# Linear attention's last two tiles: the gating, the state copy, the turned outputs and the sums in another order

**Trace summary.** How to read it: one execution, slowest core, us unless ns; L and a number is a source line. 1 busy time by engine, 2 the same in 40 slices (tenths; PEclk the granted TensorE clock), 3 DMA queues, 4 the chain that set the end, 5 groups by cost and what they waited for, 6 DMA issues and landing times. The chain is left out here.

```text
span 653.8 us, 11670 instructions; the slowest of 8 cores (644.7 to 653.8 us)
## 1 busy us (share of the span) xinstructions
PE 569.1 (87%) x4477; PEld 357.8 (55%) x4477; DVE 501.3 (77%) x743; ACT 347.9 (53%) x507; POOL 295.7 (45%) x228
## 2 busy tenths in 40 slices
PE   0699789999999999999699998876369699889996
PEld 0577435777777776775265554444145466534443
DVE  5799971789898778784379999997987779877313
ACT  1734243889876768773255455453283623245772
POOL 0353282333332333200587788775247999910000
PEclk9999989999999999999899999996769889989999
DMA  8499065699999999994367655543296222020000
GB/s 245 158 250 301 2 157 149 214 292 317 323 295 334 318 305 326 318 285 147 102 169 226 186 176 146 147 142 117 84 299 227 88 83 80 3 66 1 5 2 33
DMA packets 43917, 116.32 MB, mean 178 GB/s; under 512 B 7763, under 2 KB 8531, under 8 KB 39376
## 3 DMA queue, kind: packets, MB, share of 16 engines
q1 hardware_dynamic: 33936, 89.66, 43.0%
q0 software_dynamic: 8960, 25.67, 13.8%
q10 hardware_dynamic: 960, 0.18, 0.2%
HBM read 99.23 MB, written 19.43 MB: 181 GB/s over the span
## 5 line engine op out<-in xcount | busy, mean ns | idle before, releaser
L700 POOL DMA_INDIRECT ex_xg<-rows_scratch,m_tokens x64 | 72.1, 1127 | 129.3 <-PE bank L851 107.6
L790 DVE SCALAR_TENSOR_TENSOR ex_wl<-m_ex_stage,ex_wh 128x2048 f16<-128x2048 f32 x32 | 73.7, 2302 | 21.9 <-ACT ex_wh L721 21.9
L64 PE MATMUL bank<-ex_xT,ex_wh 128*128 128x256 f16 x256 | 69.8, 273 | 0.8 <-DVE ex_wl L790 0.8
L66 PE MATMUL bank<-ex_xT,ex_wl 128*128 128x256 f16 x256 | 69.8, 273 | 0.0
L65 PE MATMUL bank<-ex_xT,ex_wh 128*128 128x256 f16 x256 | 69.8, 273 | 0.0
L1042 POOL DMA_INDIRECT la_parts<-y_scratch,m_slots x48 | 61.4, 1278 | 12.0 <-issue 11.6
L721 ACT ACTIVATE ex_wh<-m_ex_stage 128x2048 f16<-128x2048 f32 x32 | 60.9, 1904 | 5.2 <-PEq L259 5.2
L1819 DVE TENSOR_REDUCE m_mx<-bank 128x1 f32<-128x512 f32 (+2 forms) x96 | 49.0, 551 | 12.4 <-PE bank L1936 9.5
L1799 ACT ACTIVATE m_stage<-bank 128x1024 f32<-128x1024 f32 (+3 forms) x64 | 41.0, 651 | 19.9 <-PE bank L1956 12.6
L64 PE MATMUL bank<-ex_wh,ex_hh 128*128 128x512 f16 x128 | 48.5, 379 | 0.1
L65 PE MATMUL bank<-ex_wl,ex_hh 128*128 128x512 f16 x128 | 48.5, 379 | 0.0
(11 more groups left out here) (304 smaller groups left out, 1546.3 us busy)
## 6 DMA issues: line engine op xcount, KB each, us to landing
m_ex_stage<-in_WE SPq DMA_DIRECT2D x34, 1024.0 KB, 10.9
y_scratch<-ex_y SPq DMA_DIRECT2D x32, 512.0 KB, 9.5
m_x<-in_x SPq DMA_DIRECT2D x16, 256.0 KB, 3.5
la_side<-in_w1T SPq DMA_DIRECT2D x8, 512.0 KB, 6.1
la_side<-in_w2T SPq DMA_DIRECT2D x8, 512.0 KB, 6.6
m_stage<-in_w1T SPq DMA_DIRECT2D x4, 1024.0 KB, 12.3
m_stage<-in_w2T SPq DMA_DIRECT2D x4, 1024.0 KB, 11.5
rows_scratch<-ln_xt SPq DMA_DIRECT2D x8, 256.0 KB, 2.1
```

The costliest lines, as they stand in the source:

```text
L64: pe.matmul(out, w_hi, x_hi, start=start, stop=False, **kw)
L66: return pe.matmul(out, w_lo, x_hi, start=False, stop=stop, **kw)
L700: pool.indirect_dma_start(xg[:, t % XR, :], None, m.rows_dram, bass.IndirectOffsetOnAxis(ap=m.tokens[:, at:at + 1], axis=0), **bound).then ...
L790: dve.scalar_tensor_tensor(wl[:, i % WR, :], stage[:, i % SR, :], WS, wh[:, i % WR, :], ALU.mult, ALU.subtract).then_inc(w_lo, 1)
```

**Starting point.**

| quantity | value |
|---|---|
| time, median of 3 runs | 658.4 us (655.85 to 659.65) |
| the profiled execution's own time | 655.63 us |
| its span on its slowest core (core 1) | 653.8 us |
| spans of the 8 cores | 644.7 to 653.8 us |
| TensorE busy | 569.1 us, 87% |
| VectorE busy | 501.3 us, 77% |
| ScalarE busy | 347.9 us, 53% |
| GpSimd busy | 295.7 us, 45% |
| mean granted TensorE clock, core 1 | 0.954 |

**Task.**

```python
xn = _layernorm(x, axis=-1)
kv = jnp.einsum('bhncd,bhnce->bhnde', kc, vc)
scum = jnp.cumsum(kv, axis=2)
zcum = jnp.cumsum(kc.sum(axis=3), axis=2)
num = jnp.einsum('bhncd,bhnde->bhnce', qc, scum)
den = jnp.einsum('bhncd,bhnd->bhnc', qc, zcum)[..., None] + 1e-06
out = gc * (num / den)                     # gc: sigmoid gate
s = out @ ow + ob
...
acc = acc + g[:, None] * h                 # mixture: K = 6 experts for each token
g = _silu(shared + moe_out)
x = x + s * g
xn = _layernorm(x, axis=-1)                # next layer
```

**Patch.** In the last iteration ScalarE copies the second chunk's state ahead of making the high halves of tile 6. VectorE sums only three of the six expert rows of tile 6 before it gates that tile, and the other three behind the gating; tile 6's silu comes behind the last division. Tile 7's sums, which were spread in three portions between other steps, all come behind its low halves. TensorE turns tile 7's outputs between the two halves of tile 6's projection. The arithmetic is the same.

```diff
--- before.py
+++ after.py
@@ -1128,9 +1128,11 @@
                 act.activation(qT[:, :, :], m.bank[:, QT_BANK, :].rearrange("p (c t) -> p c t", c=DC),
                                ACT.Copy).then_inc(qT_sb, 1)
                 state(j, 0)
-                if j:
+                if j and j + 1 < NB:
                     high(j - 1)
                 state(j, 1)
+                if j + 1 == NB:
+                    high(j - 1)
                 if j:
                     tanh_of(j - 1)
                 if j + 1 < NB:
@@ -1257,6 +1259,8 @@
                     bias_qk(j + 1)
                 if j:
                     gate(j - 1)
+                if last:
+                    combine(j - 1, range(K // 2, K))
                 if not last:
                     cosines(j + 1)
                 if j:
@@ -1264,27 +1268,26 @@
                 if not last:
                     turn(j + 1)
                     bias_v(j + 1)
-                if j:
-                    silu_of(j - 1)
+                    if j:
+                        silu_of(j - 1)
                 divide(j)
                 if not last:
                     map_qk(j + 1)
                     if j:
                         bias_o(j - 1)
-                    combine(j)
+                    combine(j, range(K if j < NB - 2 else K // 2))
                     if j >= 3:
                         moments_of(j - 3)
-            combine(NB - 1, range(0, 2))
+            silu_of(NB - 2)
+            moments_of(NB - 4)
+            gate(NB - 1)
             bias_o(NB - 2)
-            gate(NB - 1)
-            combine(NB - 1, range(2, 3))
             low(NB - 1)
-            combine(NB - 1, range(3, K))
-            moments_of(NB - 4)
+            combine(NB - 1)
+            bias_o(NB - 1)
+            moments_of(NB - 3)
             silu_of(NB - 1)
-            bias_o(NB - 1)
             add_x(NB - 1)
-            moments_of(NB - 3)
             dve.wait_ge(side_used, SIDES)
             dve.tensor_reduce(m.magnitude[:, :], sums[:, :, :], AX.X, ALU.add)
             moments_of(NB - 2)
@@ -1343,16 +1346,17 @@
                     mm = pe.transpose(m.bank[:, QT_BANK, c * P:(c + 1) * P], ao[:, c * P:(c + 1) * P], m.ident[:, :])
                 mm.then_inc(ao_mm, 1)
 
-            def project_out(j):
+            def project_out(j, ks=range(DC)):
                 pe.wait_ge(ao_lo, j + 1)
 
                 pe.wait_ge(qk_biased, min(j + 3, NB))
                 if j:
                     pe.wait_ge(o_biased, j)
-                for k in range(DC):
+                for k in ks:
                     mm = split_product(pe, m.bank[:, OUT, :], aoh[:, j % 2, k, :], aol[:, j % 2, k, :],
                                        weight(4, 0)[:, k, :], weight(4, 1)[:, k, :], k == 0, k == DC - 1)
-                mm.then_inc(o_mm, 1)
+                if DC - 1 in ks:
+                    mm.then_inc(o_mm, 1)
 
             project(0, (2,))
             for j in range(NB):
@@ -1375,9 +1379,11 @@
                 pe.wait_ge(qT_sb, j + 1)
                 outputs(j, 0)
                 outputs(j, 1)
-                if j:
+                if j and j + 1 < NB:
                     project_out(j - 1)
+            project_out(NB - 2, range(0, DC // 2))
             turn_outputs(NB - 1)
+            project_out(NB - 2, range(DC // 2, DC))
             project_out(NB - 1)
```

**Forecast.** VectorE was taken to bind the end of linear attention; an earlier division and tile 7 gating, partly given back by the last sums, end the block at 465.4 instead of 467.4 us: 1.6 us likeliest, 656.8 us, range 653.8 to 659.8.

**After the run.** The edit hardly moved the run time (-0.41%).

The changed kernel takes 655.04 us as a median, against 658.03 us for the kernel before in the same comparison; the ratio is 0.9959 with a 95% interval of 0.9941 to 0.9976, so 0.41% or about 2.7 us faster, and between 1.6 and 3.9 us.

What follows compares the result with a forecast made beforehand.

Steps and rivals of the forecast that it cites:

- VectorE binds and that its waits are what there is to win: End of linear attention: VectorE's last moments at 467.23 us close the block; the change removes no work.
- the division would end 2.8 us earlier: Last division on VectorE: ends near 449.4 us instead of 452.2, and without the 0.73 us wait.
- the three sums behind the gating at 3.3 us and the low halves at 0.9: VectorE after gating tile 6: three sums 3.3 us, low halves 0.9 us, then the division 1.25 us.
- the gating within the sums and the state copy both serve the early copy: Tile 6: gated near 443.3 us with three sums behind it; the 1.14 us state copy no longer waits for it.
- tile 7 would be gated 3.3 us earlier: Tile 7's gating on VectorE: near 452.5 us instead of 455.8, its outputs turned between the projection's halves.
- the forecast had them all at half: First six products of tile 6's projection: 0.63 us each at half clock, pipelined at 0.43 us, together 2.6 us.
- part is given back by the sums at the end: Tile 7's sums, which filled VectorE's waits, now stand behind its low halves and run to 460.8 us.
- 1.75 were foreseen: Low halves of tile 7 on VectorE: 1.75 us beside GpSimd's work.
- the waits of 0.7 and 0.8 us for the turned outputs and for tile 6's product: VectorE near the end: waits about 0.7 us and about 0.8 us; before, it waited 1.48 us there.
- the six sums take 6.58 us and not 5.1: Tile 7's six sums on VectorE: 0.77 to 1.3 us each, together 5.1 us.
- TensorE's clock would decide between more and less: Tile 6's projection: a TensorE that stays at half clock was the strongest way to the other side, near 659.6 us.
- The case named as the strongest way to a slower kernel: TensorE stays at half clock: tile 6's product ends near 454.8 us, block at 468.5, time near 659.6 us; no chance given.

**Why the prediction was right, and where its steps were off.**

The prediction was 656.8 us, within half a per cent of the kernel before, by 0.8 to 2.5 us saved with 1.6 likeliest; the measured time is 655.04 us, 2.7 us (1.6 to 3.9) less than before. The changed stretch, from the last mapping of q and k to the next block, shrank by 1.75 us as a mean of the cores in one profiled execution of each kernel, and nothing changed behind it. That this is so near to 1.6 is partly luck: the sum had terms that were too favourable and terms that were too harsh, and they cancelled, as told below. Half clock and full clock stand below for the two levels of TensorE's granted clock, at which one of its fp16 products takes 0.63 or 0.38 us; projecting a tile takes twelve of them.

**Main cause.** In the last tile, ScalarE's copy of the second chunk's state no longer waits behind the high halves of tile 6 (ScalarE's fp16 roundings of the gated output; VectorE's low halves are the remainders), which wait for that tile's gating, which stood behind six sums of 6.66 us on VectorE, and TensorE needs that copy for the products that VectorE divides. The copy's last instruction starts 7.51 us into the stretch instead of 11.33, the division 11.77 instead of 13.80, and VectorE idles 2.08 us instead of 4.93. With the ScalarE reordering alone the stretch took 28.81 us, against 30.26 us before and 28.51 us for the whole change; with both parts that make the copy early undone and all else kept, it took 30.30 us, and the gain was gone. The earlier division is no matter of TensorE's clock: with the reordering alone the division came 1.8 us earlier on each of the eight cores, whether tile 6 was projected at half clock or at full. How much the other parts add to the reordering is not shown: on cores that projected tile 6 at full clock the stretch took 27.3 us with it alone and 27.6 to 27.7 us with the whole change, and the time ratios, 0.998 (0.9951 to 1.001) and 0.9959 (0.9941 to 0.9976), overlap.

**That VectorE binds and that its waits are what there is to win** was right: its busy time rose by 1.1 us while the stretch got shorter.

**That the division would end 2.8 us earlier** was too much: it comes 2.0 us earlier. The step that failed took the three sums behind the gating at 3.3 us and the low halves at 0.9. Beside GpSimd's products and additions they took 4.1 to 4.7 us and 1.75 us. With tile 6's sums left whole ahead of its gating, the low halves took 0.93 us and the division came 0.33 us earlier still.

**That the gating within the sums and the state copy both serve the early copy** was told as one step, and the prediction gave no share to either. The runs show that each does it alone (28.81 us with the copy alone, 28.85 us with the gating alone), and that with the copy in, the gating within the sums costs rather than brings: without it the stretch takes 27.94 us as a mean, 0.57 us less, of which 0.3 to 0.4 us are left between cores with tile 6's projection at full clock (27.2 us instead of 27.6 to 27.7).

**That tile 7 would be gated 3.3 us earlier** came out at 3.36 us as a mean, but by luck: the division was 0.8 us less early than forecast, and five of eight cores ran at least five of the first six products at full clock, where the forecast had them all at half. On the three cores with all six at half clock the gating comes 2.7 us earlier. With the turning behind the whole projection it comes 1.67 us later as a mean and the stretch takes 29.90 us; between cores of like clock that costs 0.9 to 1.1 us. So with VectorE's new order the split product is worth its price, but only behind the early copy.

**That part is given back by the sums at the end** was right in kind: the low halves of tile 7 come 3.39 us earlier, the end only 1.75 us, so 1.64 us are given back. With VectorE's old order behind the division the stretch takes 29.86 us, mostly since VectorE's last bias then waits 1.25 us as a mean for the projection of tile 7, of which 7 to 12 of the twelve products ran at half clock. In the changed kernel the six sums stand ahead of that bias and nothing waits; all twelve products ran at full clock there, so how much is the order and how much the clock stays open. The terms were off in both directions: the low halves of tile 7 take 0.69 us, as GpSimd's product starts behind them, where 1.75 were foreseen, the waits of 0.7 and 0.8 us for the turned outputs and for tile 6's product are nil on the four cores at full clock, but the six sums take 6.58 us and not 5.1, since the first of them now meet GpSimd's two operations.

**That TensorE's clock would decide between more and less** was right as a mechanism, but mis-sized. The forecast took the first half of the projection at half clock everywhere. In the kernel before, no core ran the projection free of it (4 to 7 of 12 products at half clock). In the changed one four of eight cores did, and there the stretch is 27.6 us; three with six such products have 29.1 to 29.2 us, and one with eleven has 30.2 us. Between four cores and three that is 1.5 us for the same program, about the gain forecast, and it is why core 1 won 2.83 us and core 7 only 0.3 (30.5 before). Full clock seems to come with the early copy: in the two kernels without it no core of sixteen ran all twelve products at full clock, in the six with it 17 of 48 did, each kernel in one execution. The case named as the strongest way to a slower kernel, half clock all through, had 1.1 us lost; the core that came nearest to it, with eleven of twelve, lost nothing.

The windows of tile 6's projection with tile 7's turned outputs in the changed kernel show it, first core 1 and then core 0 (length, then busy times of TensorE, its weight loads, VectorE, ScalarE and GpSimd, the granted clock, DMA share, GB/s):

```profile
core 1: us, PE busy (x) PEld busy (x) DVE busy (x) ACT busy (x) POOL busy (x), PEclk, DMA share, GB/s
450.97:454.20 3.23, 3.20 (x16) 1.49 (x16) 3.07 (x9) 1.03 (x3) 0.00 (x0) 1.00 0.00 0
```

```profile
443.08:448.00 4.92, 4.90 (x16) 2.30 (x16) 3.17 (x9) 1.57 (x3) 0.00 (x0) 0.65 0.00 0
```

The same sixteen instructions take 3.23 us at a granted clock of 1.00 and 4.92 us at 0.65, of two levels of 1.2 and 2.4 GHz. Ahead of it, TensorE on both cores does its outer products and outputs in small fp32 products (2.12 and 3.31 us), and then idles 0.93 us on core 1 and 1.09 us on core 0. On cores 6 and 7 the outputs ran at full clock, TensorE was done sooner, idled 4.1 us, and began the projection at half clock. In the kernel before, TensorE idled 2.1 to 3.4 us ahead of the second outputs on all cores and began the projection at half clock. The Trainium skill, TensorE: Matmul & The Clock Gate, section "What's actually happening", says that activity releases the throttle. The trace agrees as far as the two cores with the longest gap ahead of the projection, 6 and 7, began it at half clock. But the gap alone doesn't sort the cores: cores 2 and 5 idled 2.19 us ahead of it and ran it at full clock, core 0 idled 1.09 us and began it at half clock. What sets that difference stays open. What half clock does to VectorE is seen on core 7 after:

```profile
453.56 0.69 DVE L1203 TENSOR_TENSOR la_ag<-bank,m_x 128x512 f32<-128x512 f32 x1 [1.04 <-PE bank L1346]
...
454.17 0.63 PE L66 MATMUL bank<-m_la_parts,la_aol 128*128 128x512 f16 x1
...
455.84 0.69 DVE L1226 SCALAR_TENSOR_TENSOR la_s<-bank,m_la_parts 128x512 f32<-128x512 f32 x1 [1.58 <-PE bank L66]
456.44 0.68 DVE L1231 TENSOR_TENSOR la_aol<-la_ag,la_aoh 128x512 f16<-128x512 f32 x1
```

The gating waits 1.04 us for the turned outputs and the bias 1.58 us for the product; on core 1 both waits are nil.

**What to carry to other kernels.**

When an engine that copies a result for a pacing chain also serves a side chain, look at what its in-order queue waits for: here a copy of 1.14 us stood behind a conversion that waited 5.64 us for another engine, and reordering the two alone brought 1.45 us of the stretch, where the whole change brought 1.75. Parts of a change that free the same wait don't add up, so try each alone and each undone; the kernel without one of these parts had a shorter stretch than the whole (27.94 against 28.51 us). Where cores drift by several microseconds, measure the changed stretch from a common instruction on every core, and compare cores that were granted a like clock before a difference is put down to the order of instructions: of the 1.4 us that undoing the split product cost as a mean, about 1.0 was left between such cores.

**What the runs showed of the hardware.**

A VectorE instruction with two operands in SBUF takes longer beside a GpSimd elementwise instruction. The timeline of core 1 after, VectorE's last two sums of tile 6 and GpSimd's work:

```profile
445.92 3.31 DVE L1212 SCALAR_TENSOR_TENSOR m_acc<-la_parts,m_gates,m_acc 128x512 f32<-128x512 f32 x2
...
446.97 1.72 POOL L1058 TENSOR_TENSOR la_s<-la_s,la_silu 128x512 f32<-128x512 f32 x1
...
448.76 1.60 POOL L1061 TENSOR_TENSOR m_x<-m_x,la_s 128x512 f32<-128x512 f32 x1
449.16 1.75 DVE L1231 TENSOR_TENSOR la_aol<-la_ag,la_aoh 128x512 f16<-128x512 f32 x1
```

The sums take 0.77 us when GpSimd is idle (1.53 us for two, in the kernel before at 452.19 us) and 1.65 us here; the low halves take 1.75 us where they start while GpSimd is at work and 0.69 us where GpSimd starts behind them (at 454.84 us). GpSimd's own product takes 1.72 us here, against 1.27 us in the kernel before at 455.97 us. The Trainium skill, SBUF — State Buffer, section "SBUF: two separate sides", calls the shared port pair "an exclusive lock, not a bandwidth split", which holds for an instruction of VectorE with two SBUF inputs against one of GpSimd that reads SBUF; the trace agrees, as the low halves start 1.20 us before GpSimd's addition ends (at 450.36 us) and take 1.06 us longer. So moving VectorE's work into time that looked free raised its busy time from 25.34 to 26.43 us.
